# Weighing of two attention slots side by side, output products in the next slot, value product behind q/k in even slots

### Which function is being tuned?

```python
def mha(xq, ctx, wq, wk, wv, wo, bo):          # B = 16, sq = sk = 256, D = 256, H = 16, DH = 64
    q = (xq @ wq).reshape(b, sq, H, DH).transpose(0, 2, 1, 3)
    k = (ctx @ wk).reshape(b, sk, H, DH).transpose(0, 2, 1, 3)
    v = (ctx @ wv).reshape(b, sk, H, DH).transpose(0, 2, 1, 3)
    scores = jnp.einsum('bhqd,bhkd->bhqk', q, k) / math.sqrt(DH)
    attn = jax.nn.softmax(scores, axis=-1)
    out = jnp.einsum('bhqk,bhkd->bhqd', attn, v)
    return out.transpose(0, 2, 1, 3).reshape(b, sq, INNER) @ wo + bo

h1 = adaln(x, t, norm1_w, norm1_b)
x = mha(h1, h1, attn1_wq, attn1_wk, attn1_wv, attn1_wo, attn1_bo) + x
h2 = adaln(x, t, norm2_w, norm2_b)
x = mha(h2, context, attn2_wq, attn2_wk, attn2_wv, attn2_wo, attn2_bo) + x
h3 = adaln(x, t, norm3_w, norm3_b)
x = glu_ff(h3, ff_w1, ff_b1, ff_w2, ff_b2) + x
...
x = x + moe(x, router_w, wg, wu, wd)           # 8 experts, 2 of them for each token
```

### Which lines change?

The weighing products of slots s-1 and s are made in odd slot s, one after the other, into the two halves of bank 5; one ScalarE copy and one VectorE subtraction of 512 columns in odd slots take the place of those of 256 columns in every slot. Both output products stand in the next even slot. In even slots the value product stands behind the q/k projections, and ScalarE's copy of it behind that of q/k. The transposed probabilities have two buffers and the probabilities one (it was the other way round). The triangular mask `upper` moves into a buffer that is free at the routing and is made there instead of at the start.

```diff
-        parts = sb("parts", [P, 30208], F32R)
+        parts = sb("parts", [P, 30720], F32R)
...
-        upper = sb("upper", [P, P])
...
         W = DK * DI
-        parts_cut = carve(parts, [W] * 10 + [2 * DK * P] * (2 * NR) + [DK * GS] * 4 + [GS] * 4 + [S] * 2)
+        parts_cut = carve(parts, [W] * 10 + [2 * DK * P] * (2 * NR) + [DK * GS] * 4 + [GS] * 4 + [2 * S] * 2)
         wv_p = [[parts_cut[4 * a + i].rearrange("p (k n) -> p k n", k=DK) for i in range(2)] for a in range(2)]
...
             pool.memset(minus_half[:, :], -0.5).then_inc(const_set, 1)
-            pool.memset(upper[:, :], 1.0).then_inc(const_set, 1)
-            pool.wait_ge(const_set, 4)
+            pool.wait_ge(const_set, 3)
             pool.affine_select(out=ident[:, :], in_=ident[:, :], compare_op=ALU.not_equal, fill=1.0, base=0,
                                pattern=[[-1, P]], channel_multiplier=1).then_inc(const_set, 1)
-
-            pool.affine_select(out=upper[:, :], in_=upper[:, :], compare_op=ALU.is_gt, fill=0.0, base=0,
-                               pattern=[[1, P]], channel_multiplier=-1).then_inc(const_set, 1)
 
...
         def front_pe(pe):
-            pe.wait_ge(const_set, 6)
+            pe.wait_ge(const_set, 4)
             pe.wait_ge(lead_loaded, 16 * 3)
...
         v_at = [v.rearrange("p (t n) -> p t n", t=BT) for v in cut_b[2:4]]
-        probs = [[cut_b[4 + 2 * n + u].rearrange("p (t k) -> p t k", t=BT) for u in two] for n in two]
-        pT = [v.rearrange("p (k q) -> p k q", k=BT) for v in cut_b[8:10]]
+        probs = [v.rearrange("p (t k) -> p t k", t=BT) for v in cut_b[4:6]]
+        pT = [[cut_b[6 + 2 * n + u].rearrange("p (k q) -> p k q", k=BT) for u in two] for n in two]
         nT3 = ctxT
...
             return 5 if g == 0 and l else 6
+
+        def pair_of(N):
+            return N // 2
+
+        def half_of(s):
+            return slice(s % 2 * S, (s % 2 + 1) * S)
 
...
 
+        upper = col[:, 0:P]
+
         def routing_iotas(pool):
             pool.iota(expert_i[:, :, :], [[0, NT], [1, E]], base=0, channel_multiplier=0).then_inc(iota_set, 1)
             pool.iota(token_i[:, :], [[P, NT]], base=0, channel_multiplier=1).then_inc(iota_set, 1)
             pool.iota(iota_i, [[1, P]], base=0, channel_multiplier=0).then_inc(iota_set, 1)
+            pool.memset(upper, 1.0).then_inc(iota_set, 1)
+            pool.wait_ge(iota_set, 4)
+            pool.affine_select(out=upper, in_=upper, compare_op=ALU.is_gt, fill=0.0, base=0,
+                               pattern=[[1, P]], channel_multiplier=-1).then_inc(iota_set, 1)
 
         def routing_constants(dve):
-            dve.wait_ge(iota_set, 3)
+            dve.wait_ge(iota_set, 5)
             dve.tensor_copy(iota_row, iota_i)
...
             dve.tensor_scalar(next_p, token_f[:, 0:1], 1.0, None, ALU.add)
-            dve.tensor_tensor(less, upper[:, :], ones[:, :], ALU.subtract)
+            dve.tensor_tensor(less, upper, ones[:, :], ALU.subtract)
             dve.memset(first_t, 1.0).then_inc(consts_set, 1)
...
                     for t in range(BT):
-                        last = act.activation(probs[N % 2][u][:, t, :], bank[u][:, t * S:(t + 1) * S], ACT.Exp,
+                        last = act.activation(probs[u][:, t, :], bank[u][:, t * S:(t + 1) * S], ACT.Exp,
                                               bias=nmx[:, u, t:t + 1], accum_out=rsum[:, u, t:t + 1])
                     last.then_inc(exp_ready, 1)
 
                 def save_pT(g, s, u):
                     act.wait_ge(pT_done, 2 * (SL * g + s) + u + 1)
-                    act.activation(pT[u][:, :, :], bank[2 + u][:, :].rearrange("p (k q) -> p k q", k=BT),
+                    act.activation(pT[s % 2][u][:, :, :], bank[2 + u][:, :].rearrange("p (k q) -> p k q", k=BT),
                                    ACT.Copy).then_inc(pT_saved, 1)
...
                 def o_hi(g, s):
-                    act.wait_ge(o_done, SL * g + s + 1)
-                    act.activation(o_p[0], bank[5][:, S:2 * S], ACT.Copy).then_inc(o_hi_ready, 1)
+                    act.wait_ge(o_done, pair_of(SL * g + s) + 1)
+                    act.activation(o_p[0], bank[5][:, :], ACT.Copy).then_inc(o_hi_ready, 1)
 
...
                         exps(g, s + 1, 0)
-                    if s + 2 < SL:
+                    if s + 2 < SL and (s % 2 or s == 0):
                         save_v(g, s)
...
                         save_qk(g, s + 3)
+                    if s + 2 < SL and s % 2 == 0 and s:
+                        save_v(g, s)
                     if g < G - 1:
...
                             relus_of(g + 1, range(6, 8))
                         gelu_of(g, 2)
-                    o_hi(g, s)
+                    if s % 2:
+                        o_hi(g, s)
                     if g == 0 and s + 5 in FRESH and s + 5 > FRESH[0]:
...
                             for t in range(BT):
                                 last = pe.transpose(bank[2 + u][:, k * S + t * P:k * S + (t + 1) * P],
-                                                    probs[N % 2][u][:, t, k * P:(k + 1) * P], ident[:, :])
+                                                    probs[u][:, t, k * P:(k + 1) * P], ident[:, :])
                         last.then_inc(pT_done, 1)
 
                 def weigh(s):
                     for k in range(BT):
                         for u in two:
                             o = s % 2 * P + u * DH
-                            last = pe.matmul(bank[5][u * DH:(u + 1) * DH, S:2 * S], v_at[s // 2 % 2][:, k, o:o + DH],
-                                             pT[u][:, k, :], start=(k == 0), stop=(k == BT - 1))
-                    last.then_inc(o_done, 1)
+                            last = pe.matmul(bank[5][u * DH:(u + 1) * DH, half_of(s)], v_at[s // 2 % 2][:, k, o:o + DH],
+                                             pT[s % 2][u][:, k, :], start=(k == 0), stop=(k == BT - 1))
+                    if s % 2:
+                        last.then_inc(o_done, 1)
 
                 def attend_out(g, s):
                     q, h = divmod(s, HP)
                     a = q // 2
-                    pe.wait_ge(o_ready, SL * g + s + 1)
+                    pe.wait_ge(o_ready, pair_of(SL * g + s) + 1)
                     for t in range(BT):
                         for n, (part, w) in enumerate(PASSES):
-                            last = pe.matmul(bank[6 + lane_of(q)][:, t * D:(t + 1) * D], o_p[part][:, t * P:(t + 1) * P],
+                            last = pe.matmul(bank[6 + lane_of(q)][:, t * D:(t + 1) * D], o_p[part][:, s % 2 * S + t * P:s % 2 * S + (t + 1) * P],
                                              wo_p[a][w][:, h * D:(h + 1) * D], start=(h == 0 and t == 0 and n == 0),
...
                     if q == 2:
                         pe.wait_ge(ctx_cut, DK * (g + 1))
+
+                def value(g, s):
+                    if 0 < s < SL - 2:
+                        if s % 2 == 0:
+                            pe.wait_ge(o_ready, pair_of(SL * g + s))
+                        pe.wait_ge(v_ready, (SL - 1) * g + s + 1)
+                        m = s // 2 + 1
+                        if m == HP:
+                            pe.wait_ge(ctx_cut, DK * (g + 1))
+                        proj_v(m, s % 2, 5, 0).then_inc(v_done, 1)
 
...
                         pe.wait_ge(x3T_saved, DK * (g - 1) + 1)
                         turn_tiles(pe, ctx_nat, 1, 7).then_inc(x3_turned, 1)
-                    if 0 < s < SL - 2:
-                        pe.wait_ge(o_ready, N)
-                        m = s // 2 + 1
-                        if m == HP:
-                            pe.wait_ge(ctx_cut, DK * (g + 1))
-                        proj_v(m, s % 2, 5, 0).then_inc(v_done, 1)
+                    if s % 2:
+                        value(g, s)
                     if s + 3 < SL:
                         pe.wait_ge(qk_ready, N + 3)
                         if (s + 3) % HP == 0:
                             h_wait(g, s + 3)
                         proj_qk(g, s + 3)
+                    if s % 2 == 0:
+                        value(g, s)
                     if g < G - 1:
...
                         pe.wait_ge(exp_ready, 2 * SL * (g + 1))
                         up(g, 2)
-                    if s:
+                    if s % 2:
+                        pe.wait_ge(pT_saved, 2 * N + 2)
+                        pe.wait_ge(v_ready, (SL - 1) * g + min(s, SL - 3) + 2)
+                        weigh(s - 1)
+                        weigh(s)
+                    elif s:
+                        attend_out(g, s - 2)
                         attend_out(g, s - 1)
-                    pe.wait_ge(pT_saved, 2 * N + 2)
-                    pe.wait_ge(v_ready, (SL - 1) * g + min(s, SL - 3) + 2)
-                    weigh(s)
                     if s == SL - 2:
...
                         if u == 3:
+                            attend_out(g, SL - 2)
                             attend_out(g, SL - 1)
...
                     for t in range(BT):
```

(11 more changed lines are left out.)

### What did one profiled run look like?

One profiled execution on the slowest core, in us unless ns is written; L12 is line 12 of the kernel. 1 busy time (PEld: TensorE's weight loads), 2 busy tenths in 40 slices (PEclk: granted clock), 3 DMA queues, 4 the chain that ended last, 5 costly groups with the idle time before them and its releaser, 6 DMA issues. The chain is left out here.

```text
span 2511.8 us, 50780 instructions
## 1 busy us (share of the span) xinstructions
PE 2361.5 (94%) x19574; PEld 2108.5 (84%) x19574; DVE 1789.8 (71%) x4784; ACT 1505.7 (60%) x4487; POOL 502.5 (20%) x459
## 2 busy tenths in 40 slices
PE   8889999999999999999999999999999932999997
PEld 6778898889888988888898889888988831999997
DVE  5788787777777777777787777777777667454552
ACT  3567766676667666766766676667667510444442
POOL 4330120012001201120120012001200101556553
PEclk9889999999999999999999999999999965999999
DMA  7633354225322532343244225322532411234331
GB/s 228 230 101 102 110 156 132 85 92 174 113 85 94 173 114 85 119 135 118 85 157 133 84 92 172 115 85 93 172 98 88 140 59 53 85 96 119 93 79 22
DMA packets 127228, 286.50 MB, mean 114 GB/s; under 512 B 15158, under 2 KB 69642, under 8 KB 126986
## 3 DMA queue, kind: packets, MB, share of 16 engines
q1 hardware_dynamic: 119308, 272.60, 34.3%
q0 software_dynamic: 7680, 10.65, 2.4%
HBM read 256.83 MB, written 26.38 MB: 113 GB/s over the span
## 5 line engine op out<-in xcount | busy, mean ns | idle before, releaser
L1129 ACT ACTIVATE arena<-bank,nmx 128x256 f32<-128x256 f32 x1024 | 481.6, 486 | 36.5 <-DVE nmx L1594 33.3
L1135 ACT ACTIVATE arena<-bank 128x512 f32<-128x512 f32 x464 | 255.0, 596 | 273.0 <-PE bank L1374 271.2
L1344 PE MATMUL bank<-parts 128*128 128x256 f32 x3072 | 410.8, 284 | 2.7 <-DVE parts L1589 2.5
L1344 PEld LDWEIGHTS bank<-parts 128*128 128x128 f32 x3072 | 386.3, 192 | 4.4 <-DVE parts L1589 2.9
L1594 DVE TENSOR_REDUCE nmx<-bank 128x2 f32<-128x512 f32 x512 | 330.8, 682 | 27.6 <-PE bank L1365 25.9
L1603 DVE TENSOR_SCALAR arena<-arena,rrec 128x256 f32<-128x256 f32 x1024 | 324.3, 359 | 18.0
L1382 PE MATMUL bank<-arena 128*64 128x256 f32 x2048 | 277.5, 392 | 9.2 <-ACT arena L1140 5.4
L1374 PE MATMUL bank<-ident,arena 128*128 128x128 f32 x2048 | 279.4, 279 | 0.6 <-DVE arena L1603 0.6
L977 POOL TENSOR_SCALAR veps<-aggr 128x2 f32<-128x2 f32 (+1 forms) x56 | 13.4, 240 | 1323.4 <-DVE aggr L1560 1101.1
L1365 PEld LDWEIGHTS bank<-parts 64*128 64x128 f32 x3072 | 197.1, 185 | 91.9 <-issue 84.6
L1599 DVE RECIPROCAL rrec<-rsum 128x2 f32<-128x2 f32 x512 | 84.8, 166 | 248.3 <-ACT arena L1129 247.5
(11 more groups left out here) (299 smaller groups left out, 3630.4 us busy)
## 6 DMA issues: line engine op xcount, KB each, us to landing
parts<-cut_tiles SPq DMA_DIRECT2D x372, 512.0 KB, 3.5
cut_tiles<-parts SPq DMA_DIRECT2D x24, 512.0 KB, 3.0
attn<-in_L_ffn_wd_dram SPq DMA_DIRECT2D x8, 1024.0 KB, 5.6
attn<-in_L_ffn_wg_dram SPq DMA_DIRECT2D x7, 1024.0 KB, 5.0
attn<-in_L_ffn_wu_dram SPq DMA_DIRECT2D x7, 1024.0 KB, 8.6
xg<-in_x_dram SPq DMA_DIRECT2D x12, 512.0 KB, 5.5
ctx_nat<-in_ctx_dram SPq DMA_DIRECT2D x12, 512.0 KB, 4.6
out_dram<-z SPq DMA_DIRECT2D x8, 512.0 KB, 5.1
```

What stands on the lines that cost most here:

```text
L1129: last = act.activation(probs[N % 2][u][:, t, :], bank[u][:, t * S:(t + 1) * S], ACT.Exp, bias=nmx[:, u, t:t + 1], accum_out=rsum[:, u, t: ...
L1135: act.activation(pT[u][:, :, :], bank[2 + u][:, :].rearrange("p (k q) -> p k q", k=BT), ACT.Copy).then_inc(pT_saved, 1)
L1344: last = pe.matmul(b[:, w * S:(w + 1) * S], tile[i][:, w, k, :], src[j][:, k, cols], start=(k == 0 and n == 0), stop=(k == DK - 1 and n == 2))
```

### How fast was the old version?

| what | value |
|---|---|
| median of three runs | 2511.68 us (2511.4 to 2515.26) |
| profiled execution: its own time / its span | 2513.51 us / 2511.8 us |
| TensorE matmul busy | 2361.5 us (94%) |
| TensorE weight load busy (overlaps) | 2108.5 us (84%) |
| VectorE busy | 1789.8 us (71%) |
| ScalarE busy | 1505.7 us (60%) |
| GpSimd busy | 502.5 us (20%) |
| mean granted TensorE clock | 0.967 of full speed |
| weighing matmuls (line 1382), 128x64 weights | 2048, mean 392 ns, idle before them 9.2 us |
| output product matmuls (line 1392) | 1536, mean 286 ns, idle before them 0.0 us |
| value product matmuls (line 1354) | 1536, mean 294 ns, idle before them 0.0 us |

### What was predicted before the run?

The prediction took TensorE to bound the attention and summed 2511.7 us, minus 26 us for vanished block boundaries, plus 10 us of stalls in odd slots, to about 2496 us, with a range of 2474 to 2520 us.

### Faster or slower?

The kernel needs nearly the same time, 0.44% more.

| | before | after |
|---|---|---|
| median | 2512.99 us (8 runs) | 2525.19 us (8 runs) |
| range | 2511.4 to 2515.26 us | 2519.3 to 2529.26 us |
| ratio, 95% interval | | 1.0044 (1.0032 to 1.0056) |
| span of the profiled execution | 2511.8 us | 2520.8 us |

The account below looks back on a forecast made before the run.

Parts of the forecast that it names:

- What bounds the kernel: Through the attention TensorE is the limit, busy for 198.51 of 200 us from 900 to 1100 us; VectorE and ScalarE have slack.
- The saving: In TensorE's stream, fewer boundaries between blocks: 0.15 to 0.30 us per pair of slots, 0.2 likeliest, 26 us over 128 pairs.
- The fixed 0.15 us for a block: On TensorE, each block of matmuls costs about 0.15 us fixed beside about 0.11 us for each matmul.
- The step that failed: Before the weighing in odd slots, about 0.08 us of stall each, 10 us in all; nothing new waits in even slots.
- The way to the other side: Few boundaries vanish (10 us saved), ScalarE's chain 0.2 us late per odd slot (26 us lost): 2528 us; slower overall, chance 0.20.
- The value product behind q/k: In even slots the outputs' cut ends long before the value product, now behind q/k; nothing new should wait.
- The moved mask: Before the routing it costs at most 1 us, and the shorter start gives about as much.

### Why was the prediction wrong?

It said that TensorE's stream would save 26 us (0.2 us for each of 128 pairs of slots), lose 10 us to short waits in odd slots, and end at 2496 us. It ended at 2525.19 us against 2512.99 us.

- **What bounds the kernel** was right: TensorE is busy for 215.8 to 217.3 of every 220 us in the attention and feed-forward groups, and every loss found is a wait of TensorE.
- **The saving** was right in kind and a little too large: a pair in the middle of a group went from 11.62 to 11.47 us, 0.15 us, which would be 19 us over 128 pairs. Weighing sixteen matmuls on end takes 1.88 us instead of 2 x 1.01, two output products 1.53 us instead of 2 x 0.81, and one of the two value products 0.72 instead of 0.79 us; but the q/k blocks now stand ahead of other work and take 1.51 and 1.52 instead of 1.44 us. Some boundaries were moved and not removed. The fixed 0.15 us for a block came from two block lengths (0.79 us for six matmuls, 1.44 us for twelve) that had different neighbours behind them; with the same neighbour, the output products, six take 0.72 us, half of 1.44.
- **The step that failed** is the loss. From one odd slot, where ScalarE's copy of the value product ended only 0.12 us before the paired weighing could start, it put 0.08 us of wait into each odd slot, 10 us in all, and held that nothing new would wait in even slots. An ordinary odd slot has no wait at all, and TensorE's idle time grew by 23.3 us. The losses sit in six slots of 32. In slots 0 and 30, both even, the weighing had been filler: TensorE must wait there for exponentials and normalised probabilities of the next slot whatever it does. Taken out, it leaves a hole (1.7 us without work after the q/k block of slot 0, where 0.75 us had been; 1.5 us in slot 30, where 0.6 us had been in most groups) and its 0.86 us are paid again in the slot behind. In slots 3, 21 and 29 the weighing lost the output product that stood in front of it and hid a late copy: ScalarE copies the value product behind two exponentials, and where VectorE has extra work these are late (0.46, 0.72 and 0.20 us of wait). In the kernel before the copy was as late (3.29 us into slot 21, now 3.37 us), but the output product still ran. In slot 6 TensorE turns rows of a layer norm, and VectorE makes them only behind the subtraction, which is now 512 columns wide and later: 0.35 us lost in each of seven groups.
- **The main cause, shown by runs**: with the weighings of the first and last pair of each group put back into their own slots (and the bank halves of the first two slots exchanged for it), the kernel took 2512.95 us, the time of the kernel before. With ScalarE's value copy ahead of the exponentials in odd slots, and nothing else changed, it took 2512.19 us. Each is 12 to 13 us less than the changed kernel's 2525.19 us. With both it took 2506.8 us, 0.25% faster than the kernel before (0.14% to 0.36%). So the change is a gain of about 0.15 us for each pair that was overpaid by two nearly separate sets of new waits: those at the two ends of a group, 9 us by the lengths of the groups in the profiled executions and 12 us by the medians, and those for the late value copy, 11 and 13 us.
- **The way to the other side** that it named gave 2528 us, near the measured time, by few boundaries vanishing and ScalarE's chain 0.2 us late in every odd slot. The chain of copies was part of it, but in three odd slots and by up to 0.7 us; the size agreed by chance.
- **The value product behind q/k** was taken to be neutral. It is worth 5.6 us: with the old order in even slots the kernel took 2530.77 us. The old order delays ScalarE's copies of q/k, and with them the maxima, exponentials and value copy of the next odd slot, each by 0.27 to 0.28 us in slots 20 and 21; the weighing then waited 14.5 instead of 9.0 us in all.
- **The moved mask** was taken as nothing, and no cost was found: attention began at 146.97 us instead of 149.23, but in another run of nearly the same program it began at 149.67 us, and the second group started later all the same (386.95 against 385.65 us).

The value product of slot 21 was over at 990.71 us, and the copy of it, which needed nothing else, ran only at 992.28 us, behind exponentials whose maxima were late. The Trainium skill gives the rule in "TensorE: Matmul & The Clock Gate", section "Architectural detail: the array is 16× 32×32, not 1× 128×128": ScalarE and VectorE are strict FIFO, that is, each works strictly in the order given. The trace agrees. In slot 0 TensorE waited 1.50 us in front of the scores, until 864.07 us, while the weighing of slot 0, further back in its program, could have run: ScalarE's copy out of its half of bank 5, the last thing it needed, was over at 863.02 us. The same page says under "Step-by-step: what each phase is for" that matmuls stay in program order, and the trace agrees.

What stays open: the medians put the two repairs at 12.2 and 13.0 us, the lengths of groups in the profiled executions at 8.7 us (8 x 1.08) and 10.8 us (8 x 1.35), and the change itself at 12.2 against 9.4 us. Part of the difference may be the clock, below: the executions of the changed kernel with a mean granted clock of 0.967 took 2519.3 and 2519.55 us, those with 0.964 took 2525.3 to 2529.26 us. With both repairs a group is 0.90 us shorter than before the change, where 14 pairs at 0.15 us would give 2.1 us; 0.38 us went into slot 2, 0.35 us into slot 6 and 0.36 us into an output product of the feed-forward. The new order of the copies was never run with the old, unpaired weighing, so how much of the 6 us it would bring by itself is not shown. The single buffer for the probabilities was not run by itself either; no exponential waited for it in the trace (all 58.7 us of waits were for maxima, 33.3 us before).

### What carries over to other kernels?

When work is moved within a pipelined loop on the busiest engine, look at the first and last iterations and at those that carry side work, not at an ordinary one: a block that costs its full length in the middle can be free where the pipeline fills and drains, because it stands in a wait. Before taking a block out from in front of another, compute when the latest operand of the second arrives in each kind of iteration, and what stands before that copy in the queue of the engine that makes it. And where merging saves tenths of a microsecond per pair, keep the old form at the edges and put copies that free a bank ahead of work that may have to wait.

### What did the runs show of the hardware beside this?

What a block of matmuls takes on TensorE, from its start to the start of the next, depends on what comes next. Six matmuls of 256 columns take 0.72 us ahead of the output products, 0.79 us ahead of q/k, and 0.81 us ahead of the weighing or of the scores; twelve of q/k take 1.44 us ahead of the output products and 1.51 to 1.52 us ahead of the value product or the weighing. The profile gives value product, q/k and output product the same form, so the form alone does not set this price, and what does stays open. Eight weighing matmuls take 1.01 us and sixteen 1.88 us.

The granted clock fell for some microseconds in single groups, out of a busy stretch, and came back. In the profiled execution of the changed kernel (stretches by time; the column behind POOL is the granted clock):

```profile
1360.00:1380.00 20.00, 19.86 (x179) 17.06 (x178) 15.91 (x44) 13.60 (x47) 2.39 (x1) 1.00 0.50 164
1380.00:1384.00 4.00, 4.00 (x36) 3.85 (x36) 1.98 (x3) 0.98 (x2) 0.00 (x0) 0.84 0.29 109
1384.00:1388.00 4.00, 4.00 (x27) 4.00 (x27) 2.06 (x8) 3.40 (x12) 0.00 (x0) 0.73 0.14 12
1388.00:1400.00 12.00, 12.00 (x110) 10.61 (x109) 8.45 (x25) 7.85 (x27) 0.95 (x2) 1.00 0.33 103
```

TensorE was busy for all of the 10 us before it fell, so between its two levels of 2.4 and 1.2 GHz it spent part of 8 us at the lower; the group took 238.11 us instead of 236.55. It happened once more, at 0.65 from 1856 to 1860 us and 0.92 from 1860 to 1864 us. The kernel with both repairs had such a fall in three groups (236.02 to 236.05 us instead of 234.47), the kernel before in none.
